# A fused hypergraph convolution block on one core: TensorE's float32 and bfloat16 steps of a group in one block, and the second products in four pieces over four banks

**Profiler page.** How to read it: one execution, slowest core, us unless ns; L and a number is a source line. 1 busy time by engine, 2 the same in 40 slices (tenths; PEclk the granted TensorE clock), 3 DMA queues, 4 the chain that set the end, 5 groups by cost and what they waited for, 6 DMA issues and landing times.

```text
span 546.2 us, 14005 instructions
## 1 busy us (share of the span) xinstructions
PE 530.4 (97%) x4122; PEld 493.6 (90%) x4122; DVE 443.0 (81%) x1052; ACT 439.7 (80%) x814; POOL 443.0 (81%) x485
## 2 busy tenths in 40 slices
PE   8999999999999999999999999999999999999992
PEld 7789899999999999999999999999999999999981
DVE  3787898888889788889878778987778988878796
ACT  3858898888988888889888898888889988888651
POOL 4679888889888888988888888888888888988543
PEclk9999999999999999999999999999999999999996
DMA  8134242244243334244333334333443423322112
GB/s 256 48 79 114 81 117 72 84 113 113 79 115 108 60 101 115 86 106 115 75 83 111 115 77 115 113 57 100 115 93 99 115 76 83 92 98 60 40 38 78
DMA packets 60761, 51.86 MB, mean 95 GB/s; under 512 B 6468, under 2 KB 56392, under 8 KB 60744
## 3 DMA queue, kind: packets, MB, share of 16 engines
q1 hardware_dynamic: 60744, 51.65, 34.8%
HBM read 34.80 MB, written 16.84 MB: 95 GB/s over the span
## 4 chain that ended last, share of the span: by engine, by line
PE 89%; DVE 3%; issue 3%; POOL 2%; DMA 1%; ACT 0%; POOLq 0%; DVEq 0%
PE ps_v L1098 31%; PE hid L1067 30%; PE hid L1041 10%; PE ps_y L1115 8%; PE ps_adj L1028 3%; PE ps_v L1078 2%; PE ps_adj L985 1%; DMA d_inv_all<-d_inv_rows 1%; DVE h_lo L730 1%; PE ps_y L1125 1%; DVE v_sb L765 1%; PE ps_y L1013 1%; PE ps_adj L1031 1%; PE ps_y L1011 0%; POOL sq_pair L411 0%
## 5 line engine op out<-in xcount | busy, mean ns | idle before, releaser
L1098 PE MATMUL ps_v<-w_hi,h_hi 128*128 128x258 f32 x512 | 135.9, 287 | 0.0
L1098 PE MATMUL ps_v<-w_lo,h_hi 128*128 128x256 f32 x512 | 132.6, 280 | 0.0
L520 ACT ACTIVATE h_sb<-hid,b_col 128x512 f32<-128x512 f32 x128 | 87.3, 683 | 49.2 <-PE hid L1067 49.2
L411 POOL TENSOR_TENSOR sq_pair<-h_sq 128x512 f32<-128x512 f32 x63 | 98.1, 1577 | 30.7 <-ACT h_sq L533 30.7
L1098 PE MATMUL ps_v<-w_hi,h_lo 128*128 128x258 f32 x512 | 104.2, 286 | 0.7 <-DVE h_lo L730 0.7
L1067 PE MATMUL hid<-u_hi,w_hi 128*128 128x512 f32 x256 | 102.9, 402 | 0.1
L1067 PE MATMUL hid<-u_hi,w_lo 128*128 128x512 f32 x256 | 99.9, 390 | 0.0
L1098 PEld LDWEIGHTS ps_v<-w_hi,h_hi 128*128 128x128 f32 x512 | 97.5, 191 | 0.1
L1098 PEld LDWEIGHTS ps_v<-w_lo,h_hi 128*128 128x128 f32 x512 | 96.6, 189 | 0.0
L586 ACT ACTIVATE out_sb<-z_sb,z_shift,z_rstd 128x256 f32<-128x256 f32 x120 | 62.4, 590 | 34.3 <-DVE z_shift L795 34.3
L730 DVE TENSOR_TENSOR h_lo<-h_sb,h_hi 128x1024 fp32r<-128x1024 f32 x64 | 85.4, 1334 | 3.1 <-ACT h_hi L528 2.6
(11 more groups left out here) (139 smaller groups left out, 1123.9 us busy)
## 6 DMA issues: line engine op xcount, KB each, us to landing
x_sb<-in_x SPq DMA_DIRECT2D x32, 512.0 KB, 5.9
out<-out_sb SPq DMA_DIRECT2D x31, 512.0 KB, 2.9
adj_sb<-in_adj SPq DMA_DIRECT2D x32, 256.0 KB, 5.7
d_inv_all<-d_inv_rows SPq DMA_DIRECT2D x30, 256.0 KB, 5.0
w_rows<-in_L_gnn_W SPq DMA_DIRECT2D x2, 512.0 KB, 5.8
d_inv_rows<-d_inv SPq DMA_DIRECT2D x30, 2.0 KB, 1.4
gamma_all<-in_L_gnn_gamma SPq DMA_DIRECT2D x1, 256.0 KB, 7.3
beta_all<-in_L_gnn_beta SPq DMA_DIRECT2D x1, 256.0 KB, 8.2
```

Of the source, the lines that this page charges most:

```text
L411: nc.gpsimd.tensor_tensor(sq_pair[:, i], h_sq[:, 2 * i], h_sq[:, 2 * i + 1], ALU.add).then_inc(pair_ready, 1)
L520: nc.scalar.activation(h_sb[:, hb], ps_hid[hb % 2][:, :], ACT.Relu, bias=b1_col[:, hb:hb + 1]).then_inc(h_ready, 1)
L1098: last = nc.tensor.matmul(ps_v[:, b, 0:n], h[:, hb, nodes_b], w[:, hb, 0:n], start=(piece == 0 and i == 0), stop=(piece == 2 and i == 1))
```

**Old kernel.**

| what | before |
|---|---|
| median of three runs (lowest to highest) | 547.65 us (547.26 to 549.66) |
| the profiled execution's own time | 548.03 us |
| its span, first to last instruction | 546.2 us |
| mean granted TensorE clock | 0.992 |
| busy: PE / PEld / DVE / ACT / POOL | 97 / 90 / 81 / 80 / 81 % |
| PE's waits for other engines that the trace names, in total | 9.4 us |
| first second product starts | 24.70 us |
| last second product of the last group starts | 532.69 us |
| two `hidden` products right after bfloat16 ones, starts | 261.84, 262.15, 262.39 us |
| one u_hi activation / one u_lo subtraction | 588 / 685 ns (medians) |

**Computes.**

```python
def hypergraph_conv(x, adj, W, b):
    H = (adj != 0).astype(x.dtype)
    w = adj.reshape(N, -1)[:, :C]
    xw = jnp.einsum('ncd,hd->nch', x, W)
    Dn = jnp.einsum('nce,ne->nc', H, w)
    Dn = jnp.where(Dn > 0, 1.0 / Dn, 0.0)
    Be = H.sum(axis=1)
    Be = jnp.where(Be > 0, 1.0 / Be, 0.0)
    m = Be[:, :, None] * jnp.einsum('nce,nch->neh', H, xw)
    return Dn[:, :, None] * jnp.einsum('nce,neh->nch', H, m) + b

h = jax.nn.relu(hypergraph_conv(x, adj, W1, b1))
h = layer_norm(h, gamma, beta)
y = hypergraph_conv(h, adj, W2, b2) + x
out = _layernorm(x + y)
```

**Change tried.**

- In a middle iteration the incidence steps, `make_u` and the transpose of the squares stand together, between `second` of the third graph and the last half of `second` of the fourth; before, they stood at two places, one after `mix` and one at the turn of the iteration.
- `second` has four pieces in place of three, and its first two pieces (high parts, then low parts, of the first two hidden blocks) go over all four graphs (four banks) in turn. `square_incidence` and `sums` are one group further ahead.
- The transposed squares and the small sums take other banks; `sums8` and `w2_sum` move from SBUF to PSUM.
- ScalarE, VectorE and GpSimd follow in order; the centring of W2 moves from VectorE to ScalarE; the prologue starts on a tile of ones; the last iteration's statistics come earlier.

```diff
         d_rows_out = sem("d_rows_out")
         d_all_in = [sem(f"d_all_in{p}") for p in range(2)]
 
+        ones_ready = sem("ones_ready")
         zeroed = sem("zeroed")
         consts = sem("consts")
         edge_turned = sem("edge_turned")
...
@@ -260,11 +261,18 @@
                 return h_sq[:, 0:2].rearrange("p h (c d) -> p (h c) d", d=d_in)
             return z_sb[:, :]
 
+        def sums_of(k, off):
+
+            if isinstance(k, int) and grp(k, off) < 3:
+                return ps_y[:, 0:6 * G4]
+            return ps_v[:, 1, 304:304 + 6 * G4]
+
         def turned_squares(k, off):
 
-            if isinstance(k, int) and grp(k, off) == GROUPS - 1:
-                return ps_adj[:, :].rearrange("p (j i) -> p j i", i=P)
-            return ps_v[:, :, 512 - P:512]
+            if isinstance(k, int) and grp(k, off) == 0:
+                return ps_v[:, :, 512 - P:512]
+            bank = ps_adj if isinstance(k, int) and grp(k, off) == GROUPS - 1 else ps_y
+            return bank[:, :].rearrange("p (j i) -> p j i", i=P)
 
...
@@ -342,9 +350,9 @@
 
         @block.gpsimd
         def _(pool):
+            nc.gpsimd.memset(ones_sq[:, :], 1.0).then_inc(ones_ready, 1)
             nc.gpsimd.memset(ident[:, :], 0.0).then_inc(zeroed, 1)
             nc.gpsimd.memset(ident_bf[:, :], 0.0).then_inc(zeroed, 1)
-            nc.gpsimd.memset(ones_sq[:, :], 1.0)
             nc.gpsimd.memset(minus_half[:, :], -0.5)
             nc.gpsimd.memset(eps[:, :], LN_EPS)
...
@@ -475,9 +482,13 @@
             def last_iteration(k, off):
                 h_scale(k, off - 1, (0, 1))
                 residual(k, off, 0)
+                residual(k, off, 1)
                 add_pair(k, off, 0)
-                residual(k, off, 1)
+                for q in range(2):
+                    h_scale(k, off, (q,))
                 z_scale(k, off - 1, (0, 1))
+                for q in range(2):
+                    z_scale(k, off, (q,))
 
             def iteration(k, off, first, last):
                 if first:
@@ -489,25 +500,22 @@
                 residual(k, off, 0)
                 h_scale(k, off - 1, (0, 1))
                 residual(k, off, 1)
+                if isinstance(k, int) and grp(k, off) == 1:
+                    low_at(k, off)
                 if exists(k, off + 2):
                     split_inverses(k, off + 2)
+                add_pair(k, off, 0)
+                if exists(k, off + 2):
                     weigh_high(k, off + 2)
-                add_pair(k, off, 0)
                 add_pair(k, off, 1)
                 add_squares(k, off)
                 z_scale(k, off - 1, (0, 1))
                 if exists(k, off + 3):
                     edge_columns(k, off + 3)
-                if isinstance(k, int) and grp(k, off) == 1:
-                    low_at(k, off)
                 if exists(k, off + 2):
                     low_at(k, off + 1)
 
...
@@ -612,10 +619,14 @@
                 for a in range(2):
                     nc.scalar.activation(b2_half[:, a], b2_all[:, :], ACT.Copy, scale=0.5).then_inc(b2_ready, 1)
                 h_block(k, off, 1)
-                at_high(k, off)
+                act.wait_ge(w2_meaning, 2)
+                for db in range(DB):
+                    nc.scalar.activation(w2_centred[:, db], w2_scaled[:, db], ACT.Identity, bias=w2_mean[:, db:db + 1]
+                                         ).then_inc(w2_centring, 1)
                 h_high(k, off, 0)
                 h_block(k, off, 2)
                 spread_columns(k, off + 1)
+                at_high(k, off)
                 act.wait_ge(w2_turned, 1)
                 for i in range(2):
                     nc.scalar.activation(w2_hi[:, 2 * i:2 * i + 2, 0:d_in], ps_v[:, 2 + i], ACT.Copy
@@ -634,8 +645,8 @@
             def last_iteration(k, off):
                 h_block(k, off, 0)
                 h_block(k, off, 1)
+                v_high(k, off - 1, 0)
                 h_high(k, off, 0)
-                v_high(k, off - 1, 0)
                 h_block(k, off, 2)
                 h_block(k, off, 3)
                 h_high(k, off, 1)
...
@@ -658,18 +669,18 @@
                 v_high(k, off - 1, 0)
                 h_high(k, off, 0)
                 h_block(k, off, 2)
+                square(k, off, 0)
                 v_high(k, off - 1, 1)
                 h_block(k, off, 3)
                 h_high(k, off, 1)
-                square(k, off, 0)
                 square(k, off, 1)
-                u_high(k, off + 1, 0)
+                if exists(k, off + 2):
+                    weigh_edges(k, off + 2)
+                    at_high(k, off + 1)
                 if exists(k, off + 3):
                     copy_inc_t(k, off + 3)
+                u_high(k, off + 1, 0)
                 u_high(k, off + 1, 1)
-                if exists(k, off + 2):
-                    at_high(k, off + 1)
-                    weigh_edges(k, off + 2)
 
             over_groups(act, iteration)
 
...
@@ -739,7 +754,8 @@
                 g, cols, n = grp(k, off), slice(2 * halves[0], 2 * halves[-1] + 2), len(halves)
                 done = 2 * g + halves[-1] + 1
                 wait(dve, v_done, G4 * g + 2 * halves[-1] + 2)
-                wait(dve, sq_turned, g + 1)
+                if isinstance(k, int) and g == 0:
+                    dve.wait_ge(sq_turned, 1)
                 nc.vector.tensor_scalar(h_mean[:, cols], ps_v[:, cols, d_in], -1.0 / (d_hid * d_hid), None, ALU.mult
                                         ).then_inc(h_mean_ready, n)
                 wait(dve, h_mean_ready, done)
...
@@ -900,7 +910,6 @@
                                         ).then_inc(v_lo_ready, 1)
 
             def last_iteration(k, off):
-                sum_squares(k, off - 1)
                 h_means(k, off - 1, (0, 1))
                 h_variances(k, off - 1, (0, 1))
                 normalise(k, off - 2, 0)
@@ -915,22 +924,21 @@
                 z_moments(k, off - 1, 0)
                 add_last_squares(k, off)
                 z_rows(k, off - 1, 1)
+                sum_squares(k, off)
+                for q in range(2):
+                    h_means(k, off, (q,))
+                    h_variances(k, off, (q,))
+                v_rows(k, off, 0)
+                v_rows(k, off, 1)
                 z_moments(k, off - 1, 1)
+                z_rows(k, off, 0)
                 z_variances(k, off - 1, 0)
                 z_variances(k, off - 1, 1)
-                sum_squares(k, off)
-                h_means(k, off, (0,))
-                h_variances(k, off, (0,))
-                z_shifts(k, off - 1)
-                h_means(k, off, (1,))
-                h_variances(k, off, (1,))
-                v_rows(k, off, 0)
-                v_rows(k, off, 1)
-                z_rows(k, off, 0)
                 z_moments(k, off, 0)
                 z_variances(k, off, 0)
                 z_rows(k, off, 1)
                 z_moments(k, off, 1)
+                z_shifts(k, off - 1)
                 z_variances(k, off, 1)
                 normalise(k, off, 0)
                 normalise(k, off, 1)
@@ -961,12 +968,13 @@
                 h_low(k, off, 1)
                 z_moments(k, off - 1, 0)
                 z_rows(k, off - 1, 1)
-                u_low(k, off + 1, 0)
                 z_moments(k, off - 1, 1)
                 z_variances(k, off - 1, 0)
                 z_variances(k, off - 1, 1)
+                u_low(k, off + 1, 0)
+                z_shifts(k, off - 1)
+                sum_squares(k, off)
                 u_low(k, off + 1, 1)
-                z_shifts(k, off - 1)
 
             over_groups(dve, iteration)
 
...
@@ -1073,31 +1077,38 @@
                 wait(pe, sq_all_ready, g + 1)
                 if not exists(k, off + 1):
                     wait(pe, at_ready, g + 1)
+                elif not (isinstance(k, int) and g == 0):
+                    wait(pe, z_ready, 2 * g)
                 turned = turned_squares(k, off)
                 for j in range(G4):
                     last = nc.tensor.transpose(turned[:, j], sq_all[:, j * P:(j + 1) * P], ident[:, :])
                 last.then_inc(sq_turned, 1)
 
-            def second(k, off, b, pieces=(0, 1, 2)):
+            def second(k, off, b, pieces=(0, 1, 2, 3)):
 
                 g = grp(k, off)
                 nodes_b = slice(b * P, (b + 1) * P)
                 if pieces[0] == 0:
                     wait(pe, v_ready, G4 * (g - 1) + b + 1)
-                terms = [[(h_hi, w, hb) for hb in (0, 1) for w in (w2_hi, w2_lo)] + [(h_lo, w2_hi, hb) for hb in (0, 1)],
-                         [(h_hi, w, hb) for hb in (2, 3) for w in (w2_hi, w2_lo)],
-                         [(h_lo, w2_hi, hb) for hb in (2, 3)]]
+                    if b == 1 and exists(k, off + 2):
+                        wait(pe, sums_read, g + 3)
+                    if b == G4 - 1 and exists(k, off + 2):
+                        wait(pe, d_inv_ready, g + 3)
                 for piece in pieces:
-                    if b == 0:
```

(106 more changed lines are left out.)

23 lines of the change are left out of this document (12 added, 11 removed).

**Predicted.** The prediction took TensorE to bound the kernel and summed 547.65 - 2.4 (fp32r entries) - 1.3 (end) - 0.7 (first two iterations) = 543.2 us, with a range of 540.5 to 546.0 us.

**After the run.** Change in run time: +3.1%.

| what | before | after |
|---|---|---|
| median (lowest to highest) | 547.96 us (547.26 to 549.66) | 564.01 us (563.55 to 566.75) |
| ratio after to before, 95% interval | | 1.0308 (1.0288 to 1.0327) |
| span of the profiled execution | 546.2 us | 562.3 us |
| `hidden` of the first group starts | 13.73 us | 12.16 us |
| `hidden` of the second group starts | 33.79 us | 32.11 us |

The account below looks back on a forecast made before the run.

Parts of the forecast that it names:

- TensorE bounds the kernel, the other engines have 1.7 to 2.8 us to spare.: Middle iterations: TensorE is busy all 16.13 us, each other engine has 1.7 to 2.8 us spare; only order costs can be won.
- reserves, for u and the sum of squares: Middle iterations: about 1 us left for converting u before the next hidden, about half a microsecond for GpSimd's sum of squares.
- One entry into fp32r less, 0.08 us in each of 30 iterations.: Middle iterations: fp32r entered once from other steps, before twice; 0.08 us less in each of about 30, 2.4 us in all.
- 1.3 us less at the end.: End: last group's means and roots no longer queue behind the previous group's statistics; 1.3 of the 2.9 us v_sb wait gone.
- 0.7 us less in the first two iterations, the prologue stays.: Start: 0.7 us of the first two iterations' waits gone; the prologue is otherwise TensorE's own work and stays.
- If u_hi or the squares come 0.25 us late, 550.7 us.: Strongest way to the other side: u_hi or squares 0.25 us late every iteration, 30 iterations lose 7.5 us, about 550.7 us.

**Why the prediction was wrong.**

It forecast 543.2 us, faster than before; the kernel takes 564.0 us, against 548.0 us before.

In what follows v_lo and h_lo are the low parts that VectorE makes by a subtraction for `mix` and `second` (each in two halves), at_lo is the low part of the adjacency, made by GpSimd, and z_shift a tiny operation of VectorE for the last normalisation.

**The main cause.** The change puts ScalarE's square of the first half of h before the high part of the second half, and GpSimd's weighing between its two pair sums. GpSimd's first pair sum then starts 7.0 us into an iteration (8.0 us in every second one), not 9.0 us, and from there GpSimd and VectorE hold each other up, one instruction at a time: the second subtraction that makes v_lo takes 1.58 to 1.70 us (0.69 us alone), the one that makes h_lo 1.90 to 2.06 us (1.21 us alone). Before, only one of the two was held up in an iteration, v_lo to 1.35 us or h_lo to 1.8 us in turn. h_lo comes 1 to 2 us later, TensorE waits for it, and at the end of every second iteration z_shift falls behind at_lo too (1.29 us for 0.16 us) and makes v_lo late in the next. The middle iterations take 16.35 and 17.33 us instead of 16.12 us. With these two orders put back and all the rest of the change kept, the kernel took 549.7 us: 14.3 of the 16 us. Neither order does it alone. With only ScalarE's put back it took 562.6 us: h_lo was short again, but the weighing began only 10.3 us into the iteration, and TensorE lost 0.36 us an iteration behind it. With only GpSimd's put back it took 567.5 us, with h_lo still at 1.90 to 2.09 us. With z_shift alone kept clear of at_lo it took 561.6 us.

**"TensorE bounds the kernel, the other engines have 1.7 to 2.8 us to spare."** Right for before, and the step that failed is what was concluded from it: that in the middle only the costs of order on TensorE count. The new order on ScalarE and GpSimd was put at nothing, and it cost 14.3 us. VectorE's spare time was a sum over the iteration. It was safe only because ScalarE's square kept GpSimd's first pair sum from starting before 9.0 us, when h_lo had already begun. The prediction's reserves, for u and the sum of squares, ask only what may come too late, the one for u with undisturbed durations (588 and 685 ns); it says nothing of what becomes ready sooner.

**"One entry into fp32r less, 0.08 us in each of 30 iterations."** The entry went, its 0.08 us was read rightly, and nothing came of it. The new neighbours cost as much: the four bfloat16 transposes, now between fp32r and float32 products, take 0.04 us more than between float32 and fp32r ones, and the 16 float32 products right after bfloat16 ones 0.05 to 0.06 us more. The trace of before had this too: in its first iteration, where transposes stand between `hidden` and `make_u`, they took 0.23 us and `make_u` 1.84 us. With the orders and the addresses put back, the shorter iterations took 16.12 us, what they took before the change.

**A cost that no step of the prediction had.** The first products with W1 (`hidden`, fp32r) start 0.233 us apart instead of 0.227 us, since two small tiles left SBUF and moved the rest. With both tiles' room kept empty, the pace was back (5.47 us in place of 5.59 for the 24 `hidden` products of a group). By itself that moved the time within its spread (563.2 us); on top of the old orders it brought the kernel from 549.7 to 548.6 us, and its middle iterations from 16.30 to 16.26 us on average. So I put it at 1 to 2 us of the 16 us; the time alone, with runs of 549.0 to 557.4 us on one side, does not settle it.

**"1.3 us less at the end."** The wait was sized well, from 2.9 to 1.7 us, and yet the end is not shorter. z_shift of the group before the last is now done after the last group's means, so its store of 512 KB is issued at 556.91, 0.8 us before the last stores; before, it went 6.1 us ahead of them. In each fence below the first row goes from the last product of `second` to the last result in SBUF, the second from there to the end (its last number is the DMA's GB/s). Before, then after:

```profile
532.69:543.90 11.21, 3.58 (x12) 2.04 (x10) 8.31 (x28) 2.07 (x4) 4.53 (x8) 0.70 0.18 61
543.90:546.20 2.30, 0.00 (x0) 0.00 (x0) 0.00 (x0) 0.00 (x0) 0.00 (x0) 0.50 0.50 167
```

```profile
547.83:557.02 9.19, 2.63 (x12) 1.55 (x10) 8.25 (x31) 2.07 (x4) 4.53 (x8) 0.83 0.00 1
557.02:562.30 5.28, 0.00 (x0) 0.00 (x0) 0.01 (x1) 0.00 (x0) 0.00 (x0) 0.50 0.58 200
```

The last results come 2.0 us sooner after the last second products, and the DMA then takes 3.0 us more, with a whole group's output still to be moved. The same order of stores stood in the kernel with the old orders and addresses (5.3 us from the last result to the end); no run took it out by itself.

**"0.7 us less in the first two iterations, the prologue stays."** The 0.7 us was about right: the first two iterations took 36.3 us in place of 37.2. That the prologue stays was wrong: `hidden` of the first group starts 1.6 us sooner. TensorE gets its first products at 1.00 us instead of 2.22 us. Of the same eight float32 products in the prologue before (first fence) and after (second):

```profile
8.63 1.91 PE L1031 MATMUL ps_adj<-h_sq 128*128 128x128 f32 x8
10.34 0.63 PE L985 MATMUL ps_y<-ident_bf,inc_bf 128*128 128x128 bf16 x4
```

```profile
8.24 1.06 PE L1035 MATMUL ps_adj<-h_sq 128*128 128x128 f32 x8
9.13 0.60 PE L1168 MATMUL ps_v<-ident,w_rows 128*128 128x128 f32 x4
```

They take 1.71 us before and 0.89 us after to the next start. The trace's record of the granted clock begins, at 1.00, 11.46 us into the span before and 4.42 us into it after; what a profile prints for a stretch ahead of that is no measurement. In both kernels back-to-back float32 products of this size start 0.213 us apart ahead of that moment and 0.111 us apart behind it, about the ratio of the two levels of 1.2 and 2.4 GHz. So I read the eight products before as run at the lower level and those after at the higher, and the shorter prologue as the higher level coming 7.0 us sooner. In all seven kernels that start on the tile of ones the record begins between 4.4 and 6.6 us; that the earlier start brings this was not tried by itself.

**"If u_hi or the squares come 0.25 us late, 550.7 us."** The direction was right and so was the worry that slack is thin, but neither of these is what came late: TensorE had no regular wait for u_hi, u_lo or the squares. The price was 20.8 us against the forecast (564.0 - 543.2), not 7.5 us.

What stays open: why the changed kernel alternates between two lengths in a fixed rhythm was only read from the traces, and whether it is w1, u or another tile whose address slows `hidden` was not tried.

**What to carry to other kernels.**

An operation on two engines that block each other must not be moved by its inputs' readiness alone: look at what the other engine runs at the new moment, and add both durations. A producer that comes sooner can cost more than one that comes later, if it wakes GpSimd while VectorE makes what TensorE needs next. And before types are grouped on TensorE, price every kind of neighbour that the new order creates, from places of the old trace where such neighbours stand already.

**What the runs showed of the hardware that was not expected.**

- The pace of fp32r products with 512 moving columns depends on where tiles lie in SBUF. Leaving out tiles of 8 and 32 bytes a partition, which moves all that are laid out behind them, took it from 0.227 to 0.233 us (six in 1.36 and in 1.40 us). It was 0.233 us in all five kernels with the new addresses, and 0.228 us on average in the two that got the old ones back. The 256-column products kept 0.118 to 0.119 us in all.
- An operation of VectorE on four elements a partition stood for 1.29 us because it began 0.01 us after one of GpSimd's; 0.07 us the other way, and it took 0.16 us.
- Changes of type on TensorE cost 0.08 us from bfloat16 into fp32r and 0.05 us from bfloat16 into float32 (one start distance of 0.20 in place of 0.12 us, and of 0.165 in place of 0.112 us). Four bfloat16 transposes between fp32r and float32 products took 0.235 us, between float32 and fp32r ones 0.196 us: the first is 0.01 us longer, the last 0.03 us. From fp32r into float32 nothing was seen (first distance 0.110 us, then 0.112 us).
